# First attention: probabilities turned as flat rows in pieces of 103, values placed by 32-byte transfers, rows normalised on ScalarE

**Profile.** One profiled execution on the slowest core, in us unless ns is written; L12 is line 12 of the kernel. 1 busy time (PEld: TensorE's weight loads), 2 busy tenths in 40 slices (PEclk: granted clock), 3 DMA queues, 4 the chain that ended last, 5 costly groups with the idle time before them and its releaser, 6 DMA issues. The chain is left out here.

```text
span 2591.7 us, 65241 instructions
## 1 busy us (share of the span) xinstructions
PE 2333.9 (90%) x20661; PEld 1964.1 (76%) x20661; DVE 1768.8 (68%) x4260; ACT 1468.4 (57%) x4173; POOL 800.0 (31%) x907
## 2 busy tenths in 40 slices
PE   1899998689997999999999999999999999988807
PEld 1677776657776888888888888888888888865407
DVE  4888887777776666666666666666666666567896
ACT  1566666322222666666666666666666666545965
POOL 0777776500000323333333333333333233250000
PEclk9999999589998999999999999999999999989958
DMA  5000000000000000000000000000000000000004
GB/s 138 19 14 15 12 14 7 0 1 0 0 0 3 6 5 5 5 5 4 4 5 5 5 5 5 5 5 5 4 4 5 5 5 4 5 0 0 0 0 130
DMA packets 54484, 29.64 MB, mean 11 GB/s; under 512 B 12529, under 2 KB 51954, under 8 KB 54434
## 3 DMA queue, kind: packets, MB, share of 16 engines
q1 hardware_dynamic: 49024, 25.02, 3.5%
q10 hardware_dynamic: 5410, 4.00, 0.7%
HBM read 20.61 MB, written 8.39 MB: 11 GB/s over the span
## 5 line engine op out<-in xcount | busy, mean ns | idle before, releaser
L1119 POOL TENSOR_TENSOR a_probs<-a_probs,a_rden 128x410 f32<-128x410 f32 x512 | 445.2, 870 | 991.4 <-DVE a_rden L1141 991.4
L1223 ACT ACTIVATE a_probs<-bank,a_negmax 128x205 f32<-128x205 f32 x1024 | 434.1, 431 | 430.5 <-DVE a_negmax L1135 429.2
L1176 DVE TENSOR_TENSOR a_g_lo<-bank,a_g_hi 128x512 fp32r<-128x512 f32 x256 | 177.1, 692 | 307.8 <-ACT a_g_hi L1251 246.3
L1135 DVE TENSOR_REDUCE a_negmax<-bank 128x2 f32<-128x410 f32 x512 | 297.1, 580 | 61.6 <-PE bank L50 60.4
L48 PE MATMUL bank<-a_kv_hi,a_g_hi 128*128 128x206 f32 x1024 | 303.5, 296 | 5.5 <-DVE a_g_lo L1176 2.4
L1307 PE MATMUL bank<-ident,a_probs 128*128 128x128 f32 (+1 forms) x2048 | 307.6, 272 | 0.0
L1339 PE MATMUL bank<-a_kv,wq_wk 128*128 128x128 f32 x2048 | 298.0, 289 | 0.8 <-DVE a_kv L1164 0.8
L1339 PEld LDWEIGHTS bank<-a_kv,wq_wk 128*128 128x128 f32 x2048 | 249.4, 192 | 44.3 <-issue 43.2
L50 PE MATMUL bank<-a_kv_hi,a_g_lo 128*128 128x206 f32 x1024 | 282.2, 276 | 0.0
L49 PE MATMUL bank<-a_kv_lo,a_g_hi 128*128 128x206 f32 x1024 | 282.0, 275 | 0.0
L1320 PE MATMUL bank<-a_turned_probs,a_v 128*64 128x128 f32 (+1 forms) x4096 | 281.4, 278 | 0.0
(11 more groups left out here) (294 smaller groups left out, 5039.1 us busy)
## 6 DMA issues: line engine op xcount, KB each, us to landing
a_ctx<-in_ctx SPq DMA_DIRECT2D x128, 38.5 KB
x_parked<-x SPq DMA_DIRECT2D x64, 64.0 KB, 1.6
x<-x_parked SPq DMA_DIRECT2D x16, 256.0 KB, 2.9
out_x<-x SPq DMA_DIRECT2D x16, 256.0 KB, 2.4
a_mask<-in_mask SPq DMA_DIRECT2D x16, 154.0 KB, 2.5
gate_up_raw<-in_gate_up ACTq DMA_DIRECT2D x1, 768.0 KB
blockstart<-in_blockstart ACTq DMA_DIRECT2D x1, 512.0 KB
wq_by_dim<-in_wq ACTq DMA_DIRECT2D x1, 512.0 KB
```

The lines of the kernel that those rows point to most:

```text
L1119: nc.gpsimd.tensor_tensor(probs[:, s % 4, :, :], probs[:, s % 4, :, :], rden[:, 2 * s:2 * s + 2].unsqueeze(2).to_broadcast([P, 2, J]), ALU ...
L1135: nc.vector.tensor_reduce(negmax[:, 2 * s:2 * s + 2], SCORES[s % 2][:, :].rearrange("p (h j) -> p h j", h=2)[:, :, 0:J], AX.X, ALU.max, ne ...
L1176: nc.vector.tensor_tensor(g_lo[:, 512 * c:512 * c + 512], GB[:, :], g_hi[:, 512 * c:512 * c + 512].bitcast(F32), ALU.subtract).then_inc(g_ ...
L1223: e = nc.scalar.activation(probs[:, s % 4, i, :], SCORES[s % 2][:, 256 * i:256 * i + J], ACT.Exp, bias=negmax[:, h:h + 1], accum_out=den[: ...
```

**Timings so far.**

- median of three runs: 2595.16 us (2591.68 to 2596.08)
- profiled execution, its own time: 2593.45 us
- its span in the trace: 2591.7 us
- TensorE busy: 2333.9 us (90%), 20661 matmuls
- VectorE busy: 1768.8 us (68%)
- ScalarE busy: 1468.4 us (57%)
- GpSimd busy: 800.0 us (31%)
- granted TensorE clock, mean: 0.96

**Reference program.**

```python
q = query.reshape(N, Q, H, D)      # the normalised rows of x, H = 16, D = 8
k = key.reshape(N, K, H, D)        # ctx, K = 77
v = value.reshape(N, K, H, D)      # ctx again
energy = jnp.einsum('nqhd,nkhd->nhqk', q, k)
energy = jnp.where(mask == 0, jnp.float32(-1e+22), energy)
attn = jax.nn.softmax(energy / jnp.sqrt(jnp.float32(E)), axis=-1)
out = jnp.einsum('nhqk,nkhd->nqhd', attn, v).reshape(N, Q, H * D)
return out @ w_out.T + b_out
...
x = x + _L0_xattn_ref(ctx_1024, ctx_1024, _layernorm(x, axis=-1), mask, L0_xattn_w_out, L0_xattn_b_out)
x = x + _L0_ffn_ref(...)
x = x + _L1_xattn_ref(...)
x = x + _L1_ffn_ref(...)
```

**Modification.** The four heads of a group, 4 x 77 = 308 columns, are turned as one flat row in three pieces of 103 columns that begin at 0, 103 and 205 (column 205 is in two pieces, and its value row in the last one is left zero). Evictions are 103 x 384 instead of 77 x 512. The values are no longer spread by GpSimd but written straight from DRAM into a zeroed tile, by six transfers a batch whose contiguous runs are 32 bytes. The normalised rows are made by ScalarE as rstd * x + offset, with all offsets made once by VectorE.

```diff
+    ROWS = 103
+    CHUNKS = (0, ROWS, W - ROWS)
...
-        v = core.sb("a0_v_by_head", [S, 4, 4, D + 8], F32)
-        ones = core.sb("a0_ones", [S, 4, 4, 8], F32)
+        v = core.sb("a0_v_by_row", [ROWS, 4, 3, 4, 32], F32)
...
-        turnedP = core.sb("a0_turned_probs", [S, 2, 4, 512], F32)
+        turnedP = core.sb("a0_turned_probs", [ROWS, 2, 4, 3 * P], F32)
...
             def load(b, k, first):
                 if not first:
-                    wait(sp, v_ready, b - 3)
                     wait(sp, ctx_stat_done, b - 3)
                     wait(sp, turned, b - 3)
                 sp.dma_start(ctx[:, k, :], dram["ctx"][b]).then_inc(ctx_in[k], 16)
 
+            def load_values(b, k):
+                wait(sp, av_done, b - 3)
+                for i in range(4):
+                    for c, first in enumerate(CHUNKS):
+                        lo = max(S * i, first + (c == 2))
+                        hi = min(S * i + S, first + ROWS)
+                        if lo < hi:
+                            sp.dma_start(v[lo - first:hi - first, k, c, :, 8 * i:8 * i + 8],
+                                         dram["ctx"][b, lo - S * i:hi - S * i].rearrange("s (g i c) -> s g i c", g=4, i=4)[:, :, i, :]).then_inc(v_in[k], 16)
...
-            with sp.Fori(1, NB // 4) as i:
+            sp.wait_ge(zeroed, 1)
+            for k in range(4):
+                load_values(k, k)
+            def refill(i, first):
                 sp.wait_ge(mask_ready, i)
                 load_masks(i)
                 for k in range(4):
                     load(4 * i + k, k, False)
+                    if k >= 2 or not first:
+                        load_values(4 * i + k - 2, (k + 2) % 4)
+
+            refill(1, True)
+            with sp.Fori(2, NB // 4) as i:
+                refill(i, False)
+            load_values(NB - 2, 2)
+            load_values(NB - 1, 3)
...
-            def values(t, k):
-
-
-                pool.wait_ge(ctx_in[k], 4 * (t - k) + 16)
-                wait(pool, av_done, t - 3)
-                diagonal = v[:, k, :, :].rearrange("s i c -> s (i c)")[:, 0:4 * (D + 8)].rearrange("s (i c) -> s i c", i=4)[:, :, 0:D]
-                nc.gpsimd.tensor_tensor(diagonal.rearrange("s i (g c) -> s i g c", g=4)[:, :, :, 0:8],
-                                        ctx[:, k, :].rearrange("s (g i c) -> s i g c", g=4, i=4),
-                                        ones[:, :, :, :], ALU.mult).then_inc(v_ready, 1)
...
-            def normal_rows(t):
-
-                wait(dve, turned, t)
-                nc.vector.tensor_scalar(xn[:, :], T["x"][:, t, :], T["mean"][:, t, :], T["rstd"][:, t, :], ALU.subtract, ALU.mult).then_inc(xn_ready, 1)
...
-            normal_rows(0)
+            nc.vector.scalar_tensor_tensor(offset[:, :, :], T["mean"][:, :, :], -1.0, T["rstd"][:, :, :], ALU.mult, ALU.mult).then_inc(offset_ready, 1)
...
+            def normal_rows(t):
+
+                wait(act, turned, t)
+                nc.scalar.activation(xn[:, :], T["x"][:, t, :], ACT.Identity, bias=offset[:, t, :], scale=T["rstd"][:, t, :]).then_inc(xn_ready, 1)
...
-                nc.scalar.copy(turnedP[:, p, g, :], PT[g % 2][0:S, :]).then_inc(kept, 1)
+                nc.scalar.copy(turnedP[:, p, g, :], PT[g % 2][0:ROWS, 0:3 * P]).then_inc(kept, 1)
...
                 if n is not None:
                     for g in range(4):
                         exponential(n, g, k % 2)
+                if ahead is not None:
+                    normal_rows(ahead)
                 if last is not None:
                     keep_probs(last, 2, 1 - k % 2)
                     keep_probs(last, 3, 1 - k % 2)
...
-                for i in range(4):
-                    mm = pe.transpose(PT[g % 2][0:S, i * P:(i + 1) * P], probs[:, p, 4 * g + i, :], T["ident"][:, :])
+                flat = probs[:, p, 4 * g:4 * g + 4, :].rearrange("p i s -> p (i s)")
+                for c, first in enumerate(CHUNKS):
+                    mm = pe.transpose(PT[g % 2][0:ROWS, c * P:(c + 1) * P], flat[:, first:first + ROWS], T["ident"][:, :])
                 mm.then_inc(probs_turned, 1)
...
-                    pe.wait_ge(v_ready, m + 1)
+                    pe.wait_ge(v_in[k], 24 * (m - k) + 96)
                     wait(pe, oT_ready, m)
                     wait(pe, x_ready, m)
-                for i in range(2 * half, 2 * half + 2):
+                for c in ((0, 1), (2,))[half]:
                     for g in range(4):
-                        at = i * D + 32 * g
-                        mm = pe.matmul(AV[32 * g:32 * g + 32, 0:128], v[:, k, :, :].rearrange("s i c -> s (i c)")[:, at:at + 32],
-                                       turnedP[:, k % 2, g, i * P:(i + 1) * P], start=(i == 0), stop=(i == 3))
+                        mm = pe.matmul(AV[32 * g:32 * g + 32, 0:128], v[:, k, c, g, :],
+                                       turnedP[:, k % 2, g, c * P:(c + 1) * P], start=(c == 0), stop=(c == 2))
```

More of the change, by code:

```diff
@@ L313, in attention0 @@
         xn = core.sb("a0_xn", [P, D], F32)
+        offset = core.sb("a0_row_offset", [P, NB, 1], F32)
         q_hi = core.sb("a0_q_hi", [P, 2, P], F32R)
@@ L333, in attention0 @@
         mask_ready = core.sem("a0_mask_ready")
-        v_ready = core.sem("a0_v_ready")
+        v_in = [core.sem(f"a0_v_in{k}") for k in range(4)]
         xn_ready = core.sem("a0_xn_ready")
+        offset_ready = core.sem("a0_offset_ready")
         turned = core.sem("a0_turned")
@@ L380, in _ @@
                     load(4 * i + k, k, False)
+                    if k >= 2 or not first:
[5 more added lines that the diff above has]
+            load_values(NB - 1, 3)
         @block.gpsimd
         def _(pool):
-            nc.gpsimd.memset(v[:, :, :, :], 0.0).then_inc(zeroed, 1)
-            nc.gpsimd.memset(ones[:, :, :, :], 1.0).then_inc(zeroed, 1)
+            nc.gpsimd.memset(v[:, :, :, :, :], 0.0).then_inc(zeroed, 1)
             nc.gpsimd.memset(heads[:, :, :], 0.0).then_inc(zeroed, 1)
+            pool.wait_ge(zeroed, 2)
+            nc.gpsimd.tensor_tensor(heads[:, :, :], heads[:, :, :], T["headmask"][:, :].unsqueeze(2).to_broadcast([P, 4, S]), ALU.add).then_inc(zeroed, 1)
             pool.wait_ge(zeroed, 3)
-            nc.gpsimd.tensor_tensor(heads[:, :, :], heads[:, :, :], T["headmask"][:, :].unsqueeze(2).to_broadcast([P, 4, S]), ALU.add).then_inc(zeroed, 1)
-            pool.wait_ge(zeroed, 4)
             def by_head(t, p):
@@ L423, in step @@
                     scale(n, 1, k % 2)
-                if t is not None:
-                    values(t, (k + 1) % 4)
             by_head(0, 0)
-            values(0, 0)
             pipelined_by_four(pool, NB, 3, step)
@@ L431, in _ @@
         def _(dve):
-            dve.wait_ge(zeroed, 4)
-            def normal_rows(t):
-                wait(dve, turned, t)
-                nc.vector.tensor_scalar(xn[:, :], T["x"][:, t, :], T["mean"][:, t, :], T["rstd"][:, t, :], ALU.subtract, ALU.mult).then_inc(xn_ready, 1)
+            dve.wait_ge(zeroed, 3)
             def mask_rows(i):
@@ L482, in step @@
             def step(batch, k):
-                done, n, t, ahead = batch(-3), batch(0), batch(1), batch(2)
+                done, n, t = batch(-3), batch(0), batch(1)
                 if n is not None:
@@ L491, in step @@
                     keep_max(n, 3)
-                if ahead is not None:
-                    normal_rows(ahead)
                 if t is not None:
@@ L510, in _ @@
             ctx_statistics(0, 0)
-            normal_rows(1)
             pipelined_by_four(dve, NB, 3, step)
@@ L516, in _ @@
             nc.scalar.preload_act_table(ACT.Exp)
-            act.wait_ge(zeroed, 4)
+            act.wait_ge(zeroed, 3)
             def high_rows(t, p):
@@ L542, in step @@
             def step(batch, k):
-                late, last, n, t = batch(-2), batch(-1), batch(0), batch(1)
+                late, last, n, t, ahead = batch(-2), batch(-1), batch(0), batch(1), batch(2)
                 if last is not None:
@@ L556, in step @@
                     keep_outputs(late)
+            act.wait_ge(offset_ready, 1)
+            normal_rows(0)
             high_rows(0, 0)
+            normal_rows(1)
             pipelined_by_four(act, NB, 3, step)
@@ L561, in _ @@
         def _(pe):
-            pe.wait_ge(zeroed, 4)
+            pe.wait_ge(zeroed, 3)
             def turn_rows(t, k):
```

**Forecast.** TensorE, busy 222.4 of 230.0 us, was taken to bound the first attention. Saving 0.72 us a batch, less what is given back, left 0.57; 64 batches gave 36 us, so 2560 us, range 2538 to 2590.

**Outcome.** The kernel now needs 2.1% more time.

The changed kernel takes 2648.79 us, median of 4 runs (2646.59 to 2649.52), against 2594.8 us (2591.68 to 2596.08, 4 runs) for the kernel before: a ratio of 1.0208, 95% interval 1.0191 to 1.0226. It is slower by 54 us; 2560 had been forecast.

The account below looks back on a forecast made before the run.

Parts of the forecast that it names:

- TensorE sets the pace before: In the first attention, TensorE is the limit: busy 222.4 of 230.0 us, one batch step every 5.84 us.
- TensorE saves 0.72 us a batch: 0.40 by four turns fewer, 0.32 by four products fewer: First attention: twelve of sixteen turns remain, 2.08 to 1.68 us; twelve of sixteen value products remain, 0.32 us saved.
- 0.15 us of it is given back: First attention: 0.13 us becomes waiting ahead of the scores, and some of a 0.1 us later output copy shows; 0.57 remains.
- that part of the sum: Projection in the first attention: ScalarE's output copy comes about 0.1 us later, and some of that shows.
- the 36 of the sum: First attention: total predicted gain in us, 0.57 us a batch over 64 batches.
- ScalarE's normalisation costs the 0.28 us of a copy of the same shape: First attention: row normalisation moved to ScalarE takes about the 0.28 us of its 128x128 copy.
- The transfers cost engine time only: 24 ns a packet, 1.8 us a batch, hidden: Value transfers: 1,232 pieces a batch, spread evenly 77 packets an engine at 24 ns, 1.8 us, hidden.
- Started several steps ahead: Value transfers in the first attention start several steps before use, so their 1.8 us an engine and batch stays hidden.
- The way to end slower that was foreseen: Value transfers: pieces land on five engines, 246 packets each, 5.9 to 7.4 us a batch; slower by over 0.2%: chance 0.15.
- The 2695 us named for it: Kernel time if value pieces load five engines: at 30 ns, 1.6 us over the step times 64, about 100 us.

**Why the prediction was wrong.**

The main cause of the measured outcome is the time that SyncE takes to issue the value transfers. Six a batch hold it for 5.87 us; with the load of `ctx`, a quarter of a mask load and the gaps between them that is 6.96 us, more than TensorE's step of 5.74 us before. SyncE issues without a pause, the load of `ctx` stands behind the value transfers in its list, and TensorE waits for it: 29.5 us of the 200 us between 200 and 400 us at the place where the rows are turned, and no time there before (12 of the 20 waits, 11.8 us, are put down to no cause by the profile). Where only the addresses in DRAM were changed so that source and destination are both written as rows x 4 pieces x 8 numbers (below: cut alike), where the changed kernel has the source as one run of pieces, with all transfers and all 1,232 pieces of 32 bytes kept, six issues took 2.67 us and the kernel 2565.72 us instead of 2648.79.

- *TensorE sets the pace before.* Right: it was 97% busy (the step of 5.84 us was a single one; the mean of 63 was 5.74), and once SyncE was out of the way fewer turns and products did shorten the step, to 5.30 us (63 steps from 85.0 to 419.1 us in the run with the source cut alike).
- *TensorE saves 0.72 us a batch: 0.40 by four turns fewer, 0.32 by four products fewer.* The saving on the turns was about right, 0.44 us: sixteen take 2.24 us in the timeline of before (1.04 + 0.60 + 0.60) and twelve 1.80 us after (0.82 + 0.49 + 0.49). The products were over-priced: four of them alone take 0.43 us, more than half of 0.64 for eight, so 0.21 us is saved, where the sum had 0.32. The rest of the turns and products of before, for the sums (start, duration; sixteen records are eight products):

```profile
200.64 0.60 PE L598 MATMUL bank<-ident,a_probs 128*77 128x128 f32 x4
201.17 0.64 PE L611 MATMUL bank<-a_turned_probs,a_v_by_head 77*32 77x128 f32 x16
201.89 0.60 PE L598 MATMUL bank<-ident,a_probs 128*77 128x128 f32 x4
```

- *0.15 us of it is given back.* About 0.2 was: 0.65 saved (0.44 and 0.21), 0.44 seen in the step (5.74 to 5.30). The wait ahead of the scores for the last exponential grew from 0.20 us a step (6.8 us in 34) to 0.30 us (11.2 in 37), where the sum had 0.13. The product of the bias row in the projection, whose weight load now waits for ScalarE's output copy, takes 0.05 us more for each of its two records, about 0.10 us a step; that part of the sum was right. The lines of before and of the run with the source cut alike, 200 to 400 us (busy us, mean ns, idle):

```profile
L618 PE MATMUL bank<-bout_row,onerow_f 128*128 128x128 f32 x68 | 13.0, 273 | 0.0
L629 PE MATMUL bank<-bout_row,onerow_f 128*128 128x128 f32 x74 | 17.7, 321 | 0.0
```

Together the gain without the obstacle was 26 to 31 us in the runs that took it away, not the 36 of the sum. The saving on the products was put too high, and what is given back a little too low.
- *ScalarE's normalisation costs the 0.28 us of a copy of the same shape.* It takes 0.48 us, but this hardly mattered: back on VectorE, with no value transfers in the loop, the kernel took 2565.24 instead of 2567.31 us, within the spread.
- *The transfers cost engine time only: 24 ns a packet, 1.8 us a batch, hidden.* This is the step that failed. "Started several steps ahead" did not last: in the steady state a `ctx` load was issued 1.8 us before its use. The engines had even less to do than that, 10.9 ns a packet on average and 14.7% busy. The sum had no term for SyncE, the engine that issues: seven issues a batch and not one, at 0.84 us for each new one. The way to end slower that was foreseen, too many pieces on too few engines, is not what happened: the same six transfers with the same rows and pieces, only read from other addresses, took 2565.72 us, and four transfers with the same 1,232 pieces 2561.76 us. The 2695 us named for it were the price of another cause.

The Trainium skill, page "DMA: Bandwidth & Descriptors", section "Issuing engines are not separate DMA queues", calls the time on the sequencer to initiate a DMA "usually small relative to the DMA itself". Here the trace differs: the issues alone made the pace, at 0.84 us each, while the 16 engines were busy for 14.7%.

**What to carry to other kernels.**

When a change adds transfers to a loop, add up the issuing engine's own row of the timeline against the length of a step, as for any other engine; the DMA share says nothing of it. Look at how both sides of a transfer are divided into strides and counts in the built program: here a source whose rows and pieces happened to run on evenly was merged into one run, its destination was not, and the issue took 0.84 us instead of 0.30. A lead of a few buffers hides such a deficit for the first batches only, so the step is to be read late in the loop. A wait for one load may be caused by what stands ahead of it in the same list.

**What the runs showed of the hardware that was not expected.**

- The issue of a transfer on SyncE took 0.25 to 0.32 us with both sides written as rows x 4 x 8 or rows x 2 x 8, and 0.76 to 0.92 us with the source as one run and the destination as rows x 4 x 8, with 100 to 308 pieces in each; fewer transfers of the second kind cost less in proportion (3.90 us for four, 5.87 us for six).
- Packets of 32 bytes were cheap for the engines: with 1,232 of them a batch added, the mean time of a packet fell from 24 to 10.9 ns.
- Twelve small products in runs of eight and four took 0.64 and 0.43 us, 0.08 and 0.11 us for each.
- In the changed kernel the granted clock of TensorE was 0.92 between 200 and 400 us, where TensorE had gaps of up to 2.5 us, against 1.00 before and 1.00 in the run with the source cut alike. What this added by itself was not measured.
